# Feature-interaction tower on one core: the left factor's transfers move from SP's queue to ACT's

**Profiler page.** How to read it: one execution, slowest core, us unless ns; L and a number is a source line. 1 busy time by engine, 2 the same in 40 slices (tenths; PEclk the granted TensorE clock), 3 DMA queues, 4 the chain that set the end, 5 groups by cost and what they waited for, 6 DMA issues and landing times.

```text
span 301.5 us, 4273 instructions
## 1 busy us (share of the span) xinstructions
PE 238.9 (79%) x1730; PEld 215.2 (71%) x1730; DVE 118.6 (39%) x173; ACT 90.8 (30%) x153; POOL 148.8 (49%) x160
## 2 busy tenths in 40 slices
PE   0889200429996199999959899999698999998997
PEld 0378100429895199989959789998688899997796
DVE  0849200115775035586123475261434474230200
ACT  1300103200246114431351434223533422223503
POOL 4777777777777777777777777730000000000000
PEclk9999755557999579999998999999799999999999
DMA  6830000047774026777002776600067661000000
GB/s 197 366 91 9 7 7 8 7 145 215 226 222 120 7 57 210 220 221 225 7 7 66 231 217 215 201 4 2 0 197 225 202 222 50 2 0 2 0 0 2
DMA packets 22085, 33.23 MB, mean 110 GB/s; under 512 B 5626, under 2 KB 8250, under 8 KB 21938
## 3 DMA queue, kind: packets, MB, share of 16 engines
q1 hardware_dynamic: 17074, 31.67, 31.6%
q0 software_dynamic: 4992, 1.29, 4.7%
HBM read 6.10 MB, written 0.00 MB: 20 GB/s over the span
## 4 chain that ended last, share of the span: by engine, by line
PE 59%; POOL 25%; issue 9%; ACT 5%; DMA 1%
PE bank L542 28%; POOL emb L281 25%; PE bank L568 11%; PE bank L558 9%; PE bank L529 3%; ACT ext L301 3%; PE bank L585 2%; ACT z_sb L325 2%; PE bank L550 1%; PE bank L578 1%; PE bank L577 1%; DMA emb<-in_tbl,ids 1%; DMA ids<-in_ids 1%; PE bank L663 1%; PE bank L592 1%
## 5 line engine op out<-in xcount | busy, mean ns | idle before, releaser
L281 POOL DMA_INDIRECT emb<-in_tbl,ids x156 | 148.6, 953 | 50.0 <-issue 47.2
L542 PE MATMUL bank<-wr,right 117*128 117x128 f32 x768 | 95.2, 279 | 0.7 <-DVE right L425 0.7
L542 PEld LDWEIGHTS bank<-wr,right 117*128 117x128 f32 x768 | 92.4, 196 | 2.9 <-DVE right L425 1.0
L425 DVE TENSOR_TENSOR right<-right,bank 117x1024 f32<-117x1024 f32 x48 | 57.7, 1213 | 21.0 <-DMA right<-turned 20.9
L325 ACT COPY z_sb<-bank 128x320 f32<-128x320 f32 x64 | 40.5, 725 | 61.9 <-PE bank L558 61.2
L435 DVE TENSOR_TENSOR diag<-bank,own 128x312 f32<-128x312 f32 x64 | 26.4, 474 | 63.5 <-PE bank L550 63.5
L529 PE MATMUL bank<-ident,ext 128*123 128x128 f32 x64 | 13.6, 398 | 39.1 <-ACT ext L303 39.1
L529 PEld LDWEIGHTS bank<-ident,ext 128*123 128x123 f32 x64 | 12.5, 295 | 39.7 <-issue 39.7
L558 PE MATMUL bank<-diag,x_sb 128*128 128x320 f32 x128 | 40.0, 436 | 0.9 <-issue 0.7
L568 PEld LDWEIGHTS bank<-z_sb,w 128*128 128x128 f32 x312 | 37.5, 192 | 2.7 <-ACT z_sb L325 0.6
L568 PE MATMUL bank<-z_sb,w 128*128 128x128 f32 x312 | 39.1, 278 | 0.4 <-ACT z_sb L325 0.4
(11 more groups left out here) (52 smaller groups left out, 94.5 us busy)
## 6 DMA issues: line engine op xcount, KB each, us to landing
right<-turned SPq DMA_DIRECT2D x96, 234.0 KB
left<-turned SPq DMA_DIRECT2D x48, 78.0 KB
emb<-in_tbl,ids POOLq DMA_INDIRECT x156, 2.4
w<-in_w SPq DMA_DIRECT2D x1, 2496.0 KB, 9.3
wt<-in_wt SPq DMA_DIRECT2D x2, 512.0 KB
right<-in_w SPq DMA_DIRECT2D x1, 448.0 KB, 3.1
right<-in_w_mirror SPq DMA_DIRECT2D x1, 448.0 KB, 4.2
ids<-in_ids SPq DMA_DIRECT2D x1, 78.0 KB, 2.2
```

The lines of the kernel that those rows point to most:

```text
L281: nc.gpsimd.indirect_dma_start(out=emb[:, t % NE, f * D:(f + 1) * D], out_offset=None, in_=A[f"tbl_{f}"], in_offset=bass.IndirectOffsetOnA ...
L425: nc.vector.tensor_tensor(right[rc % NR][0:R], right[rc % NR][0:R], ps_left[q % 2][0:R, :].unsqueeze(1).to_broadcast([R, 2, COLS]), ALU.mu ...
L542: last = nc.tensor.matmul(x[:, j * O:(j + 1) * O], prod[:, j * P:(j + 1) * P], wr[0:r, k, :], start=(k == 0 and j == 0), stop=(k == KT - 1 ...
```

**Old kernel.**

| | us or share |
|---|---|
| median of three runs | 303.46 (303.31 to 303.71) |
| the profiled execution, its own time | 303.41 |
| its span in the profile | 301.5 |
| mean granted TensorE clock | 0.909 of full |
| PE busy | 238.9 us, 79% |
| POOL / DVE / ACT busy | 148.8 / 118.6 / 90.8 us |
| chain that ended last | PE 59%, POOL 25%, no recorded wait ("issue") 9%, ACT 5% |
| left transfers on SP's queue | 48 issues, 78.0 KB each |
| right transfers on SP's queue | 96 issues, 234.0 KB each |

**Computes.**

```python
e = jnp.stack([tbl_f[ids[:, f]] for f in range(39)], axis=1)       # (512, 39, 16)
X0 = Xi = e
for W in (W0, W1):                                                # W0 (39*39, 128), W1 (39*128, 128)
    z = jnp.einsum('bmd,bnd->bdmn', X0, Xi).reshape(512, 16, -1)
    Xi = jnp.einsum('bdp,po->bod', z, W)
    res.append(Xi)
z = jnp.sum(jnp.concatenate(res, axis=1), axis=-1)                # (512, 256)
h = jnp.concatenate([z, dense_ctx], axis=1)                       # (512, 272)
h = jnp.maximum(h @ W_top1 + b_top1, 0.0)                         # 512 wide
h = jnp.maximum(h @ W_top2 + b_top2, 0.0)                         # 256 wide
y = h @ W_top3
```

**Change tried.** The function that issues the three left transfers of a group moves from SP's program to ACT's, with its waits. ACT issues those of group q+1 right after it has copied `left` of group q, except that those of a tile's first group are issued just ahead of that group's own copy, since they need the newly transposed tile. SP issues the right transfers only. Buffers, copies and arithmetic stay.

```diff
             def load_left(q):
-                t, g = divmod(q, GROUPS)
-                if q >= NL:
-                    sp.wait_ge(s_left_ps, q - NL + 1)
-                for i in range(3):
-                    sp.dma_start(left[q % NL][i * NF:(i + 1) * NF, :], ...
...
                 if q % GROUPS == 0:
                     sp.wait_ge(s_turned_a, 2 * (q // GROUPS + 1))
                     sp.wait_ge(s_turned_d, 2 * (q // GROUPS + 1))
-                load_left(q)
                 for i in range(1, CHUNKS):
                     load_right(q * CHUNKS + i)
...
+            def load_left(q):
+                t, g = divmod(q, GROUPS)
+                if g == 0:
+                    act.wait_ge(s_turned_a, 2 * (t + 1))
+                    act.wait_ge(s_turned_d, 2 * (t + 1))
+                if q >= NL:
+                    act.wait_ge(s_left_ps, q - NL + 1)
+                for i in range(3):
+                    act.dma_start(left[q % NL][i * NF:(i + 1) * NF, :],
+                                  turned[t % 2][BACK + STEP * i:BACK + STEP * i + NF, g, :],
+                                  ).then_inc(s_left_in[q % NL], 16)
+
             def take_left(q):
+                if q % GROUPS == 0:
+                    load_left(q)
                 act.wait_ge(s_left_in[q % NL], 48 * (q // NL + 1))
                 if q >= 2:
                     act.wait_ge(s_prod, (q - 1) * CHUNKS)
                 nc.scalar.copy(ps_left[q % 2][0:R, :], left[q % NL][0:R, :]).then_inc(s_left_ps, 1)
+                if (q + 1) % GROUPS:
+                    load_left(q + 1)
```

More of the change, by code:

```diff
@@ L243, in _ @@
             sp.dma_start(b2[:, :], A["b2"]).then_inc(s_wt, 16)
-            def load_left(q):
-                t, g = divmod(q, GROUPS)
-                if q >= NL:
-                    sp.wait_ge(s_left_ps, q - NL + 1)
-                for i in range(3):
-                    sp.dma_start(left[q % NL][i * NF:(i + 1) * NF, :],
-                                 turned[t % 2][BACK + STEP * i:BACK + STEP * i + NF, g, :],
-                                 ).then_inc(s_left_in[q % NL], 16)
             def load_right(c):
```

**After the run.** The edit cost 7.2% of the run time.

| | before | changed |
|---|---|---|
| median | 303.58 us (303.31 to 303.85) | 327.7 us (322.81 to 330.19) |
| ratio, 95% interval | | 1.0721 (1.0648 to 1.0794), slower |
| profiled execution: time, span | 303.41, 301.5 us | 328.01, 326.2 us |
| mean granted TensorE clock | 0.909 | 0.880 |
| PE busy, and the rest of the span | 238.9, 62.6 us | 248.4, 77.8 us |

The ratio rests on undisturbed executions only (322.81 and 327.4 us of the changed kernel, at granted clocks of 0.883 and 0.874), so it is a little under the quotient of the medians; the profiled one is not among them, but lies close to the second in time and clock. In the profiled pair 24.7 us were lost, 8.2%: 9.5 us are the same matmuls taking longer, 15.2 us are TensorE standing still.

What follows compares the result with a forecast made beforehand. The prediction took TensorE to set the time from about 104 us on, with ACT in between at tile starts. Its terms, 1.8 + 0.6 + 0.9 = 3.3 us, gave 306.8 us; it forecast 306.6 us, range 303.7 to 309.2.

Steps and rivals of the forecast that it cites:

- No gain from right chunks that land sooner: First tile: right chunks land sooner with 2.35 us of left issues per group off SP, but no gain was counted.
- The issues for the next group hold ACT ahead of the takes at a tile's start: Second tile's start: three issues hold ACT 2.35 us, so the fourth interaction can't start before 116.35; +1.8 us.
- At the third and fourth tiles the top layer's matmuls cover most of it: Third and fourth tile starts: top layer's matmuls stand in between and hide most of the issue delay; +0.3 us each.
- In most groups ACT's idle time covers the issues: Most groups, away from tile starts: ACT's idle time before the interactions covers the 2.35 us of three issues.
- The left landing comes later by an estimated 0.3 us at each of three tile starts: A tile's first group: left transfers share the DMA engines with right ones, landing 0.3 us later, three times; 0.9 us.
- The first tile: First tile: TensorE then idles 9.16 us for the second tile's gathered rows, which swallows whatever is won.
- The sum: Whole kernel: 1.8 + 0.6 + 0.9 = 3.3 us of added time, 306.8 us.

**Why the prediction was wrong.**

The main cause of the measured loss: at each tile's start ACT frees the PSUM banks of the interactions (the matmuls of `diag` and `x_sb`) too late, because its program first waits for the new tile's left transfers, and these lost their place ahead of the right ones; then it issues three more ahead of the copies that free the banks (the takes). The interactions waited 18.7 us for ACT in the changed kernel and not before, and behind the waits TensorE ran at its lower clock. Both the late landing and the issues on ACT were shown to cost time alone, 2.9% and 1.8%; together they cost 7.2%, more than their sum. How far the first take of the second tile begins behind the start of its transposes goes with the loss; the two largest are equal in time, and one run stands outside the order:

| run | take begins after | TensorE then waits | ratio to before |
|---|---|---|---|
| before | 9.12 us | none | 1 |
| a tile's first left group on SP, ACT's issues behind the takes | 9.22 us | none | 1.0062 |
| the same, and every right group held until its left one landed | 9.12 us | none | 1.0123 (1.0031 to 1.0216) |
| all left on ACT, right ones held until the first landed | 11.18 us | 1.07 us | 1.0091 |
| a tile's first left group on SP, ACT's issues ahead of the takes | 11.50 us | 2.42 us | 1.0181 |
| all left on ACT, issues behind the takes | 11.92 us | 3.01 us | 1.0292 |
| nothing issued on ACT, SP's right transfers ahead of a tile's first left ones | 15.43 us | 5.83 us | 1.0719 |
| the change | 16.75 us | 7.85 us | 1.0721 |

The run outside the order has an interval that contains its neighbours' ratios, and TensorE waited elsewhere in it (3.8 us for right products). The waits in the table are those of the second tile's start only.

Point by point:

- No gain from right chunks that land sooner: held. Right products were not what TensorE waited for (0.7 us before).
- The issues for the next group hold ACT ahead of the takes at a tile's start: held in kind, low in size: 2.35 us was taken from SP's queue, and beside SP's issues ACT's took 3.3 to 3.9 us. Alone (with the first left group back on SP) they make TensorE wait 2.42 us at the second tile, where 1.8 us was forecast, and the whole kernel 1.8% slower.
- At the third and fourth tiles the top layer's matmuls cover most of it, 0.3 us left at each: held for the issues alone (with a tile's first left group back on SP TensorE waited 0 and 0.58 us for takes there), but not with the late landing in front of them: 3.22 and 3.18 us.
- In most groups ACT's idle time covers the issues: held from the second tile on, where in the changed kernel's middle groups the takes begin behind the same 2.7 us of waiting for TensorE as in the third and fourth tiles before. In the second group of the first tile it did not, and TensorE waited 4.45 us.
- The left landing comes later by an estimated 0.3 us at each of three tile starts: this is the step that failed. From first issue to copy it took 8.77, 6.72 and 6.73 us at the three tile starts, where it had been 4.06, 4.05 and 4.06: later by 4.7, 2.7 and 2.7 us. With the right transfers held back it was 4.13 us on ACT's queue too, so it is the right transfers beside them that make the left ones late. The prediction named the sharing and put no row under its size, although the kernel's text has a group's left transfers ahead of its right ones on the one queue, a place that the change gives up.
- The first tile: the prediction counted TensorE's 9.16 us of idle time behind it only as something that swallows a gain, and had no term for a loss there. The landing was late in the first tile as well (7.92 us where it was 4.18), the idle time fell to 3.99 us and was no longer set by the gathered rows, and the second tile began 3.1 us late.
- The sum had no term for the clock. With the longer waits the same top-layer matmuls took 3.78 us at a granted clock of 0.50 instead of 2.05 us at 1.00, and PE busy rose by 9.5 us in all. It is one of two reasons why the costs together exceed their sum. The other is in the waits: for takes TensorE waited 6.5 us with the late landing alone, 4.9 us with the issues alone and 18.7 us with both. At the third and fourth tiles the top layer's work hides the first part of a delay (waits of 1.89 and 0.58 us with the late landing alone, 0 and 0.58 with the issues alone, 3.22 and 3.18 with both), and at the second tile both parts were themselves longer together: the landing took 8.77 us against 6.93, the issues 3.78 against 2.85. PE busy was 241.0 and 242.3 us with either alone and 248.4 us with both (238.9 before).

The Trainium skill, page "DMA: Bandwidth & Descriptors", section "Issuing engines are not separate DMA queues", says that transfers issued by different engines run on the same 16 DMA engines and interleave, and that a second issuer only saves sequencer time. The traces agree: 4.13 us alone and 8.77 us beside the right transfers. The page "TensorE: Matmul & The Clock Gate", section "HAM oscillation — how this bites in real kernels", tells of matmuls that start again at the lower clock after a wait for DMA; that agrees with the 0.50 here, behind waits for ACT.

Left open: how the DMA engines divide their time between the two queues, which no run varied; the share of the lower clock by itself, since no run changed it without the waits; and the 0.6% that remains with the takes back in their place at a tile's start. There the second group's landing took 8.07 us and TensorE waited 2.9 us for takes in other groups; its granted clock of 0.899 does not set it apart, as some executions of the kernel before showed it on that chip too. Holding the right transfers back everywhere made new waits (3.8 us of TensorE for late products) and settled nothing.

**What to carry to other kernels.**

Where a transfer stands ahead of larger ones on one queue, that order can be worth as much as a priority, and moving it to a second queue gives it away. So price its landing as if the larger ones ran beside it, or make them wait for it (here one wait on SP brought 7.2% down to 0.9%). Before giving an in-order engine a wait or an issue, look at what stands behind it in its program and when another engine runs out of work for lack of it. A stall that grows by a few us on TensorE also costs the matmuls behind it, so two small delays in a row can cost more than their sum (here 7.2% against 2.9% and 1.8%).

**What the runs showed of the hardware.**

- In the changed kernel three issues of 39-row transfers took 2.52 us on ACT's queue at the starts of the last three tiles, and 3.3 to 3.9 us right behind the left copy, once SP's queue had been issuing for some us; on SP's queue, alone at a tile's start, they had taken 2.35 us. No copy that stands behind the issues in ACT's program began before they had ended.
- The landing of three 78.0 KB transfers beside right ones on the other queue was 6.7 to 8.8 us from the first issue against 4.1 alone. Over the longest such stretch of the changed kernel (111.42 to 120.19) the DMA engines were 68% busy at 195 GB/s. That is about 1.7 MB by the time the 0.24 MB of left transfers had landed; before, 4.06 us at 76 GB/s make about 0.3 MB (both estimates are rate times time).
- A wait of 5.83 us on TensorE was followed by 10.9 us at a mean granted clock of 0.58. In other runs, at the second tile's start as well, a wait of 3.01 us was followed by sixteen matmuls in 3.32 us (clock 0.55), and one of 2.42 us by the same matmuls in 1.95 us (clock 1.00).
